# Loading the input in two halves on two queues, with the first weights behind one half

**Profile.** The page is one execution under the profiler, slowest core; times in us unless marked ns, Lnnn a source line. Parts: engine busy times, 40 slices in busy tenths (PEclk is TensorE's granted clock), DMA queues, the critical chain, the costliest instruction groups (busy, mean ns, idle before and its releaser), DMA issues.

```text
span 159.5 us, 3173 instructions
## 1 busy us (share of the span) xinstructions
PE 136.8 (86%) x1045; PEld 82.8 (52%) x1047; DVE 125.0 (78%) x325; ACT 91.5 (57%) x251; POOL 49.3 (31%) x96
## 2 busy tenths in 40 slices
PE   7799587876398779999999988689999999599992
PEld 2344365333365233444444444344668789489981
DVE  4578775499168899999999966746578998999994
ACT  3026855372562248988899759559545476256530
POOL 8433230114001311220222223113333554365640
PEclk9999999997559999999999999999999999999999
DMA  5999101866007061440000000000000000001001
GB/s 141 376 345 329 47 0 25 176 114 88 0 7 128 0 109 30 70 60 15 6 4 8 6 0 4 6 0 0 0 4 0 0 0 2 0 6 33 0 0 33
DMA packets 8415, 8.67 MB, mean 54 GB/s; under 512 B 840, under 2 KB 6480, under 8 KB 8400
## 3 DMA queue, kind: packets, MB, share of 16 engines
q1 hardware_dynamic: 7968, 7.46, 20.3%
q10 hardware_dynamic: 432, 1.02, 1.9%
HBM read 4.94 MB, written 0.26 MB: 33 GB/s over the span
## 4 chain that ended last, share of the span: by engine, by line
PE 42%; DVE 35%; ACT 10%; issue 7%; DMA 3%; POOL 1%; POOLq 1%; DVEq 0%; ACTq 0%
PE ps L1095 9%; PE ps L1081 6%; DVE big L772 5%; PE ps L1064 5%; DVE xbo L783 5%; ACT big L419 5%; DVE big L753 4%; PE ps L1110 3%; DVE m L791 3%; DMA xs<-x 3%; DVE big L756 2%; PE ps L1113 2%; PE ps L951 2%; PE ps L970 2%; DVE xn L567 2%
## 5 line engine op out<-in xcount | busy, mean ns | idle before, releaser
L791 DVE TENSOR_REDUCE m<-ps 128x2 f32<-128x1024 f32 x32 | 38.6, 1217 | 2.0 <-PE ps L1064 1.3
L484 ACT ACTIVATE pT<-ps 128x512 f32<-128x512 f32 x64 | 34.5, 590 | 4.3 <-PE ps L1081 3.9
L323 POOL TENSOR_TENSOR big<-big 128x256 f32<-128x256 f32 x32 | 25.2, 787 | 31.9 <-DVE big L756 31.9
L508 ACT ACTIVATE big<-ps,bup 128x256 f32<-128x256 f32 x32 | 15.0, 469 | 12.5 <-PE ps L1113 12.5
L1110 PE MATMUL ps<-xnT,wexp 128*128 128x256 f32 x64 | 20.2, 397 | 1.9 <-DVE big L753 1.8
L1095 PE MATMUL ps<-pT,vaug 128*32 128x256 f32 x256 | 20.5, 391 | 0.0
L1081 PE MATMUL ps<-qst,kst 64*128 64x256 bf16 x128 | 20.0, 274 | 0.4 <-ACT pT L484 0.2
L753 DVE TENSOR_SCALAR big<-ps,w 128x256 f32<-128x256 f32 x32 | 15.2, 476 | 5.7 <-PE ps L1110 5.4
L512 ACT ACTIVATE big<-big 128x256 f32<-128x256 f32 x32 | 13.2, 414 | 10.4 <-DVE big L753 10.0
L1113 PE MATMUL ps<-xnT,wexp 128*128 128x256 f32 x64 | 19.1, 380 | 0.0
L1064 PE MATMUL ps<-kst,qst 64*128 64x512 bf16 x64 | 17.3, 396 | 2.0 <-ACT big L419 2.0
(11 more groups left out here) (132 smaller groups left out, 192.2 us busy)
## 6 DMA issues: line engine op xcount, KB each, us to landing
wexp<-gu SPq DMA_DIRECT2D x1, 2048.0 KB, 12.1
kst<-kparts SPq DMA_DIRECT2D x16, 128.0 KB, 3.2
qst<-qparts SPq DMA_DIRECT2D x16, 64.0 KB, 2.4
ctx_sb<-ctxT ACTq DMA_DIRECT2D x1, 512.0 KB, 5.3
w<-pack ACTq DMA_DIRECT2D x1, 284.0 KB, 6.2
xs<-x SPq DMA_DIRECT2D x1, 256.0 KB, 4.1
wv<-packv SPq DMA_DIRECT2D x1, 256.0 KB, 5.8
out<-xbo SPq DMA_DIRECT2D x4, 64.0 KB, 1.6
```

The costliest lines, as they stand in the source:

```text
L323: nc.gpsimd.tensor_tensor(gu3[:, n % 2, :], g1[:, n % 2, :], u3[:, n % 2, :], ALU.mult).then_inc(gu3_ready, 1)
L484: nc.scalar.activation(pT2[:, g % RING, s::2, :], psb(4 + s).rearrange("p (j q) -> p j q", j=2), ACT.Exp, scale=float(HD2) ** -0.5).then_i ...
L791: nc.vector.tensor_reduce(m2[:, qt, 2 * pair:2 * pair + 2], ps[:, s2_bank(g):s2_bank(g) + 2, :], AX.X, ALU.max).then_inc(m2_ready, 1)
```

**Old kernel.**

| | before |
|---|---|
| time, median of 3 | 161.17 us |
| time of the profiled execution | 161.25 us |
| span of the profile | 159.5 us |
| PE (matmul) busy | 136.8 us, 86% |
| DVE busy | 125.0 us, 78% |
| ACT busy | 91.5 us, 57% |
| POOL busy | 49.3 us, 31% |
| mean granted TensorE clock | 0.968 of full speed |

**Computes.**

```python
# x: 2 sequences of 256 tokens, 128 wide
x = x + attn(layernorm(x))              # 8 heads of 16, 2 key/value heads, window 32, a sink in the softmax
x = x + xattn(layernorm(x), ctx, ctx)   # 16 heads of 8, softmax over 512 keys
x = x + ffn(layernorm(x))               # router 128 -> 8, top 2; gate/up 128 -> 512, down 256 -> 128

def layernorm(x, eps=1e-05):
    m, v = mean(x), var(x)
    return (x - m) / sqrt(v + eps)
```

**Modification.** The load of x is split by batch element. The first half goes first on SyncE's queue, the second half first on ScalarE's, each with a semaphore of its own. The pack of the first weights, which was first on ScalarE's queue, is now second on SyncE's. VectorE waits for each half ahead of its moments; GpSimd waits for both ahead of `xbo`.

```diff
-        d_x, d_w1, ... = (sem(n) for n in ("d_x", "d_w1", ...))
+        d_x = [sem(f"d_x{b}") for b in range(B)]
+        d_w1, ... = (sem(n) for n in ("d_w1", ...))
         @block.sync
-            sp.dma_start(xs[:, :, :], x.rearrange("(t p) d -> p t d", p=P)).then_inc(d_x, 16)
+            sp.dma_start(xs[:, 0:2, :], x[0:S, :].rearrange("(t p) d -> p t d", p=P)).then_inc(d_x[0], 16)
+            sp.dma_start(w1[:, :], pack1).then_inc(d_w1, 16)
             sp.dma_start(wv1[:, :], packv).then_inc(d_wv, 16)
...
-            pool.wait_ge(d_x, 16)
+            for b in range(B):
+                pool.wait_ge(d_x[b], 16)
             pool.wait_ge(d_wv, 16)
...
         @block.scalar
-            act.dma_start(w1[:, :], pack1).then_inc(d_w1, 16)
+            act.dma_start(xs[:, 2:4, :], x[S:T, :].rearrange("(t p) d -> p t d", p=P)).then_inc(d_x[1], 16)
             act.dma_start(ctx_sb[:, :], ctxT).then_inc(d_ctx, 16)
...
         @block.vector
-            dve.wait_ge(d_x, 16)
             for b in range(B):
+                dve.wait_ge(d_x[b], 16)
                 moments(0, xs, tiles_of(b))
                 normalise(0, xs, tiles_of(b), b + 1)
```

More of the change, by code:

```diff
@@ L171, in build @@
         psb = lambda b: ps[:, b, :]
-        d_x, d_w1, d_wv, d_msk, d_ctx, d_w2, d_gu, d_dn = (sem(n) for n in
-                                                           ("d_x", "d_w1", "d_wv", "d_msk", "d_ctx", "d_w2", "d_gu", "d_dn"))
+        d_x = [sem(f"d_x{b}") for b in range(B)]
+        d_w1, d_wv, d_msk, d_ctx, d_w2, d_gu, d_dn = (sem(n) for n in
+                                                           ("d_w1", "d_wv", "d_msk", "d_ctx", "d_w2", "d_gu", "d_dn"))
         d_kst = [sem(f"d_kst{u}") for u in range(B * QUADS)]
```

**Estimate beforehand.** The prediction took the kernel's start as a chain of small steps, its longest piece the load of x, with TensorE's gain capped by its idle products: 161.17 - 0.56 is 160.6 us, range 160.1 to 161.4.

**Outcome.** Slower: a run takes 1.1% more time than it did.

The changed kernel took 162.89 us (median of six runs, 161.65 to 162.96), the kernel before 161.06 us (six runs, 160.08 to 161.21). The ratio is 1.0113 with a 95% interval of 1.0068 to 1.0157: slower, by 1.1%. This ratio uses all twelve executions; in the later comparisons those more than 1.5% above the fastest, most of the ones with the low clock that this document is about, were left out of the ratio, so medians and single times of all executions are given there.

The account below looks back on a forecast made before the run.

Parts of the forecast that it names:

- The load of the first half: Start of the kernel: the first half of x lands 0.8 to 1.3 us sooner, so VectorE starts with 128 KB in.
- GpSimd's power at about 5.2: Start: GpSimd clears kparts until 5.15, so its variance power moves from 5.96 to about 5.2, a gain of 0.76 us.
- TensorE's gain of at most 0.56 us: First transposes, at 7.18 before: TensorE is in idle products until 6.62, so they move by 0.56 us at most.
- No cost of the moved weights: First weights, issued about 0.5 us later, land near 4.6, or 5.1 beside other loads, before 6.62, and cost nothing.
- late weights: Way to a slower kernel: first weights take 6.2 us, land at 7.4, transposes go 0.25 us later; 161.4 us.
- I see no queue up to the cross attention that would swallow the half microsecond: From second-half transposes through strip scores, maxima and exponentials to the cross attention: the half microsecond gained reaches the end.

Follow-up runs that it names:

- the second trace of the changed kernel: The changed kernel run once more with no edit; its profiled execution took 162.89 us, the median of twelve executions 162.44 us.

**Why the prediction was wrong.**

**The main cause.** The measured 1.8 us is a difference of TensorE's clock in the executions that were compared, larger than what the loads gained. The profiled execution of the changed kernel ran from 18.74 to 25.56 us at half clock (1.2 instead of 2.4 GHz), which the profiled one of before did not; the chain went in it from 0.43 us early to 1.36 us late, and that is 1.79 us. Two variants of the changed kernel whose TensorE was equally busy up to 19 us show the same: one with GpSimd's first power held back by two more clears had no such stretch and took 160.09 us, one with both halves of x on one queue had it and took 162.90.

Five of the six executions of the changed kernel lay at a mean clock of 0.947 and 162.81 to 162.96 us, and the sixth at 0.979 and 161.65; the six of before all took 161.21 or less. Measured again beside each other, the changed kernel had a mean clock of 0.958 or less in 6 of 12 executions and the kernel before in 9 of 23, with times of 162.8 to 163.5 us in both. The kernel before has it without the change.

At two levels of the clock the changed kernel is ahead: 159.57 against 160.04 us in the fastest cluster (medians at 0.978 and above of those under 160.5, two executions against five), and 162.89 against 163.30 at 0.947 (medians of all executions at that clock, ten of the changed kernel and nine of before, two of which are no slower than the changed one). That gain of 0.4 to 0.5 us rests on these and on the traces: in a variant with three products that nothing uses in TensorE's first pause, which had no early stretch, 0.63 us of gain was still there at 28.8 us. The medians of twelve and 23 executions, 162.44 and 161.67 us, do not show it. Where the mean clock was 0.979 and the time near 161.6, the two kernels were equal within 0.1 us, and at 0.968 the two executions of the changed one lie 0.4 and 0.7 us above the median of before, 161.45. No trace of the kernel before at its low clock was taken, so that its stretch lies in the same place is inferred from the mean clock and the time.

**What brings the stretch on.** Before it TensorE works in bursts: 1.8 us busy of the 3 us from 16 to 19 us, in both kernels. With eight products that nothing uses put into the four pauses between 15 and 20 us, neither kernel's profiled execution had it, and all eight executions had a mean clock of 0.966 or more; whether the six without a trace were free of it is not shown. With three products in the first pause alone, two of 12 had a mean clock of 0.958. Whether those pauses bring the clock down differs from one execution to the next. In two kernels with the same work up to 19 us the clock stayed at 1.00 in one over the next microsecond and averaged 0.61 in the other, and the first rise of the clock, after idle products that always began at 1.17 us, moved from about 3.9 to about 5.6 us. The Trainium skill (TensorE: Matmul & The Clock Gate, section "Part 1: The HAM clock gate") says that the monitor's timing runs freely and does not restart with the kernel; by that rule the same pauses are met at another phase each time, and the traces agree in the moving first rise. What decides it in one execution was not found. Whether the change, by moving the pauses 0.4 to 0.6 us, makes the stretch more frequent stays open: counting mean clocks of 0.958 or less, and the first six of before as free of them by their times, it is 11 of 18 against 11 of 36, but most of that difference comes from the first comparison (5 of 6 against none of 6), where neighbouring executions may not be independent; the later one gives 6 of 12 against 9 of 23.

**The load of the first half, forecast 0.8 to 1.3 us sooner.** Right and a little more: the moments started at 3.47 instead of 4.84.

**GpSimd's power at about 5.2, held by its own clear.** Nearly right: 5.33, a gain of 0.63 instead of 0.76. The difference is a step that was priced at its old duration. VectorE's small addition of epsilon, which the power waits for, took 0.91 us instead of 0.17 beside GpSimd's clear, and ended at 5.18 in every kernel whose first half came early, whether it had begun at 4.27, 4.32, 4.35 or 4.85. The clear ends at 5.15. The Trainium skill (SBUF — State Buffer, section "Who interferes with whom") describes a port pair that GpSimd shares with VectorE in some of VectorE's modes, which an operation of this kind can enter, and that the one that issues first holds for its whole instruction; the common end agrees. The common end is also why putting both halves on one queue, with the moments at 4.04, lost nothing here: the power came at 5.33 again.

**TensorE's gain of at most 0.56 us behind its idle products.** The size was near, the fixed end of those products was not. They ended at 7.15 instead of 6.62 because the clock rose about a microsecond later in that execution, so the chain gained 0.43; where it rose early they ended at 6.56 and the chain gained 0.63.

**No cost of the moved weights.** Right: they landed at 5.6 instead of the estimated 5.1, and were wanted at 6.8. With them back first on their old queue, and both halves of x on the other, the kernel took 162.83 to 162.90 us in three executions and 159.53 in one, as the clock fell out. The route by which the prediction let the time rise, late weights, did not happen.

**"I see no queue up to the cross attention that would swallow the half microsecond, so it should reach the end."** This is the step that failed. It said nothing of the clock, and so took that of one profiled execution, full from its first rise to 38 us, for that of all. The runs showed in its place a stretch of 6.8 us at half clock in the middle of that path, in some executions and not in others, which cost 1.79 us. The profile's page before the change showed TensorE at less than full work between 16 and 26 us, and a half clock stretch later in the same kernel, so the hazard could be read; the kernel before alone spreads over 159.95 to 163.50 us. A sum of 0.56 us with a range that ended at 161.4 put the larger term at nothing.

**What to carry to other kernels.**

This kernel, whose TensorE works in bursts for part of the time, has several times, and a gain smaller than their distance cannot be read from the medians of a few runs: list each execution's mean granted clock and compare equal with equal, and look in a trace at where the low stretch lies, since 0.979 stood for 160.8 as well as 161.7 us. Here a gain of about 0.45 us read as a loss of 1.8. When a load is made to land earlier, look at what else the engines behind it have to finish: GpSimd's clear ran to 5.15 us, and moments at 3.47 instead of 4.04 bought nothing. And filling the pauses of TensorE is no free cure: with eight short products that nothing uses in its pauses the two traced executions had no early stretch, but lost 3.6 and 4.1 us in the cross attention, where three small loads came late; with three products no load was late.

**What the runs showed of the hardware.**

- The granted clock of the records reads 1.00 before its first change, although the idle products came 0.43 us apart, about twice their later distance. The start of a kernel is at the 1.2 GHz level in those rows whatever the column says.
- Idle products that begin at 1.17 us in every execution end at 6.56 to 7.38 us, depending on when the clock rises. A filler sized to end just before real work arrives can end 0.8 us later in another execution.
- Three of eight small loads of 16 KB took 3.0 to 3.5 us instead of 1.8 in both kernels with eight more products on TensorE, and not in the kernel with three more. In all six cases a 16 KB load of instructions on queue 8 began 0.9 to 1.1 us after the small load's issue; where it began 1.6 us after it or later, or at most 0.3 after it, the small load took 2.3 us or less. An experiment that moves the instruction loads alone was not made.
- A VectorE addition on 128 x 2 elements took 0.17 us alone and up to 0.96 beside a GpSimd clear (from 4.22 to 5.18 us in the second trace of the changed kernel).
